# Attention on one core: the vector engine's output step moved ahead of the next step's score reduction

## The chip, the cores and the metric

The kernel runs on one NeuronCore of a Trainium2 chip. The metric is device time in microseconds (us) of one execution. The engines are called by the names of the profile: PE (TensorE, with its weight loads PEld), DVE (VectorE), ACT (ScalarE), POOL (GpSimd) and SP (the queue that issues most transfers).

## What is computed

Four residual blocks on x (4 x 512 tokens x 256), in float32: a "cond" part (attention in blocks 0, 1 and 3; a mixture of experts in block 2) and a feed-forward part. The three attentions have the same form; this is what matters of the first:

```python
sim = jnp.einsum('bhid,bjd->bhij', q, k)          # 16 heads of 64, k and v shared by the heads
sim = sim + bias                                  # a bias per head, row and column; a null key ahead
sim = jnp.where(causal_mask, neg, sim)
attn = jax.nn.softmax(sim, axis=-1)
out = jnp.einsum('bhij,bjd->bhid', attn, v)
```

Blocks 1 and 3 make q and k unit vectors and take their bias from a small network of the distance; the loop that follows is the same code for all three.

## The kernel before

Each attention runs as one static schedule in `attention` (L653). A step p handles one pair of heads i, one block of 128 query rows q (0 to 3) and one batch b; there are NP = 128 steps for each attention. The order is written out: for a head pair, first q = 0, 3 for each of the four batches, then q = 1, 2 for each. So a round of 16 steps has widths (128 x (q + 1) columns) 128, 512 four times and then 256, 384 four times. Four steps (B = 4) make a group G, which shares one PSUM tile `o_ps` for its outputs.

Each engine runs its own loop over p and the engines meet in semaphores. For step p:

- PE, `scores`: for the two heads of the pair, one mask matmul each (L863) into one of only three score tiles `s_ps`, then the score matmuls (L867). The tile of half-step k = 2p + hh is free once the vector engine has read half-step k - 3; this is the wait at L862. PE runs `scores` two steps ahead.
- DVE, `largest` (L762, one instruction for each head at L776, and a short read of its accumulator): reads the scores and the bias, writes their sum for ACT, and finds the row's largest value. It frees the score tile (`s_read`). It runs one step ahead, as `largest(p + 1)` in turn p.
- ACT, `exponentials` (L821). Then PE, `turn` (L879), transposes them, and DVE (`take_pt`, L784) or ACT (L833) copies the result from PSUM.
- PE, `values` (L902): multiplies with v into `o_ps`, four steps later. The first `values` of a group waits until the group before has been taken out of `o_ps` (`out_ready`, L899).
- DVE, `put_out` (L790, its instruction at L796): once a group, multiplies `o_ps` with the inverse sums and writes the output. It waits for the last `values` of the group (`pv_done`, L795).

PE's turn p is, in this order: `scores(p + 2)`, `turn(p - 1)`, once a group `turn_sums`, and `values(p - 4)`. When p is a multiple of four, the group that `put_out` takes ends with `values(p - 5)`, the last work of PE's turn p - 1. PE's very next work is `scores(p + 2)`, whose second mask matmul waits for the first half of `largest(p + 1)`:

```python
k = 2 * p + hh
if k >= 3:
    pe.wait_ge(s_read, k - 2)
```

Of the kernel before, what the change touches and what calls it, by code (L numbers as in the profile page):

```python
# [21 lines left out]
B, S, D = 4, 512, 256  # L22
# [630 lines left out]
def attention(nc, c, l, bias_of, causal_select):  # L653
# [7 lines left out]
    with ExitStack() as stack:  # L661
# [23 lines left out]
        def bias_ap(i, q, hh):  # L685

            return bias[i % 2][hh][:, P * (QT - 1 - q):S] if cosine else bias[i % 2][hh][q][:]

        def turn_of(p):

            return p + max(0, (p - 2) // B)

        def turn_of_sums(G):

            return min((B + 1) * G + B + 2, NP + G)
# [5 lines left out]
        def pt_and_turned(p):  # L701

            blocks = 2 * (steps[p][1] + 1)
            return pt[p % 4][:, 0:P * blocks].rearrange("p (c n s) -> p c n s", n=2, s=DH), turned_tile(turn_of(p), blocks)

        def group_ap(tile, G):

            i, q, b = steps[B * G]
            last_q = steps[B * G + 1][1]
            return tile[:, b:b + 2, q:last_q + 1:last_q - q, 2 * i:2 * i + 2]  # L710

        def taken_by_vector(p):

            return steps[p][1] == 0 or steps[p][2] % 2 == 1

        @block.sync
        def _(sp):
            if cosine:
                sp.wait_ge(c.bands_stored, 32)
            for i in range(HP):  # L720
                if i >= 2:
                    sp.wait_ge(s_read, 2 * ROUND * (i - 1))
                if cosine:
                    for hh in range(2):
                        sp.dma_start(bias[i % 2][hh][:], bias_of(i, hh)).then_inc(bias_loaded[i % 2][0], 16)
                else:
                    for q in ORDER:
                        for hh in range(2):
                            sp.dma_start(bias[i % 2][hh][q][:], bias_of(i, hh, q)).then_inc(bias_loaded[i % 2][q], 16)
# [30 lines left out]
        @block.vector  # L760
        def _(dve):
            def largest(p):  # L762
                i, q, b = steps[p]
                n = P * (q + 1)
                if b == 0:
                    if causal_select:
                        dve.wait_ge(bias_ready, 2 * (QT * i + ORDER.index(q) + 1))
                    elif p % ROUND == 0:
                        dve.wait_ge(bias_loaded[i % 2][0], 32 * (i // 2 + 1))
                for hh in range(2):  # L770
                    h = 2 * i + hh
                    dve.wait_ge(s_ready, 2 * p + hh + 1)
                    if p >= 4:
                        dve.wait_ge(p_ready, 2 * (p - 4) + hh + 1)

                    nc.vector.tensor_tensor_reduce(sc[p % 4][:, hh, 0:n], s_ps[(2 * p + hh) % 3][:, 0:n], bias_ap(i, q, hh), -1.0, c.nsn[:, b, q, h:h + 1],  # L776
                                                   ALU.add, ALU.min, nmax[:, b, q, h:h + 1]).then_inc(s_read, 1)

            def take_pt(p):
                e = turn_of(p)  # L780
                dve.wait_ge(turned, 2 * (e + 1))
                if p >= 4:
                    dve.wait_ge(pv_done, p - 3)
                nc.vector.tensor_copy(*pt_and_turned(p)).then_inc(t_copied[e % 2], 1)  # L784

            def invert(G):
                dve.wait_ge(sum_ready, G + 1)
                nc.vector.reciprocal(group_ap(rinv, G), group_ap(rsum, G)).then_inc(rinv_ready, 1)  # L788

            def put_out(G):  # L790
                i, q, b = steps[B * G]
                last_q = steps[B * G + 1][1]
                e = turn_of_sums(G)
                dve.wait_ge(t_copied[e % 2], e // 2 + 1)
                dve.wait_ge(pv_done, B * (G + 1))  # L795
                nc.vector.tensor_tensor(c.out_t[:, i, :].rearrange("p (b q s) -> p b q s", b=B, q=QT)[:, b:b + 2, q:last_q + 1:last_q - q, :],  # L796
                                        o_ps[:].rearrange("p (b q) s -> p b q s", q=2), rb_sb[:].rearrange("p (b q) s -> p b q s", q=2), ALU.mult).then_inc(out_ready, 1)

            largest(0)
            for p in range(NP + B + 1):  # L800
                if p + 1 < NP:
                    largest(p + 1)
                if p % B == 0 and p > B:
                    put_out(p // B - 2)
                if 2 <= p < NP + 2 and taken_by_vector(p - 2):
                    take_pt(p - 2)
                if p % B == 1 and p > B:
                    invert(p // B - 1)
            dve.wait_ge(out_ready, NG)
# [43 lines left out]
        def _(pe):  # L853
# [40 lines left out]
            def values(p):  # L894
                _, q, b = steps[p]
                e = turn_of(p)
                pe.wait_ge(t_copied[e % 2], e // 2 + 1)
                if p % B == 0 and p:
                    pe.wait_ge(out_ready, p // B)  # L899
                for kb in range(q + 1):  # L900
                    for hh in range(2):
                        last = nc.tensor.matmul(o_ps[DH * hh:DH * (hh + 1), p % B, :], c.v[:, QT * b + kb, :],  # L902
                                                pt[p % 4][:, P * ((q + 1) * hh + kb):P * ((q + 1) * hh + kb + 1)], start=(kb == 0), stop=(kb == q))
                last.then_inc(pv_done, 1)
# [1103 lines left out]
```

## Time and profile before

| | |
|---|---|
| median of 3 runs | 2651.82 us (2648.16 to 2652.84) |
| the profiled execution, its time | 2652.84 us |
| the profiled execution, its span (first to last instruction) | 2650.9 us |
| PE busy | 2092.1 us, 79% of the span |
| DVE busy | 1082.4 us, 41% |
| ACT busy | 953.6 us, 36% |
| POOL busy | 675.4 us, 25% |
| mean granted clock of TensorE | 0.887 of full speed |

The busy shares are averages over some ten stages. The three attention loops lie at about 146 to 410 us, 650 to 902 us and 1925 to 2179 us of the span. In a row of the timeline the first number is the start in us from the span's start, the second the time to the end of the row's last instruction; "x4" are four instructions merged; in brackets stands the idle time of the engine before the row and what ended it.

### The profile page before, as it was taken

To read this page: it belongs to the slowest core of one execution; us is meant where nothing else is said; L and a number is where in the kernel's file an instruction comes from. 1 tells how busy PE (TensorE), PEld (TensorE's weight loads), DVE (VectorE), ACT (ScalarE), POOL (GpSimd) and SP (SyncE) were. 2 spreads that over 40 slices of the span, in tenths; PEclk is the share of its full clock that TensorE was granted. 3 is DMA by queue.
4 is the path that set the end of the run, shared out by engine and by line. 5 is a ranking of instruction groups with operands and counts; after the bars stand their busy time and mean duration, and the time that the engine had idled before them with its cause. 6 is when DMAs were issued, how large, how long until landed. Compare 5 with 4: busy or idle time off the path is not lost. (4 is left out here: it accounts for less than half of the span.)

```text
span 2650.9 us, 46416 instructions
## 1 busy us (share of the span) xinstructions
PE 2092.1 (79%) x16286; PEld 1496.4 (56%) x16287; DVE 1082.4 (41%) x3083; ACT 953.6 (36%) x2531; POOL 675.4 (25%) x1062
## 2 busy tenths in 40 slices
PE   3989998787999883799758833966799989459990
PEld 2467775654777663476545623853477766426660
DVE  5358772364878421000043321116477761211112
ACT  0268881055887400112112310213578860012220
POOL 1112211275111114300144253026711111230005
PEclk8899999998999995899958965988899999679995
DMA  2021106000000002223222341430000000611113
GB/s 71 17 61 42 42 22 220 15 6 17 18 18 18 19 0 96 71 95 117 78 64 84 104 148 48 159 128 9 16 18 18 18 20 1 213 67 46 46 36 101
DMA packets 105965, 158.31 MB, mean 60 GB/s; under 512 B 14586, under 2 KB 74896, under 8 KB 105772
## 3 DMA queue, kind: packets, MB, share of 16 engines
q1 hardware_dynamic: 89196, 112.77, 13.3%
q0 software_dynamic: 16576, 42.99, 4.8%
q8 instruction: 119, 1.95, 0.3%
q14 instruction: 74, 0.61, 0.1%
HBM read 120.53 MB, written 47.27 MB: 63 GB/s over the span
## 5 line engine op out<-in xcount | busy, mean ns | idle before, releaser
L821 ACT ACTIVATE att_pr<-all_h,att_nmax 128x128 f32<-128x128 f32 (+3 forms) x768 | 423.6, 554 | 159.5 <-DVE att_nmax L776 159.5
L776 DVE CUSTOM_DVE_ANT_0 all_h<-att_s_ps,att_bias,mem_nsn 128x128 f32<-128x128 f32 (+3 forms) x768 | 387.7, 542 | 174.4 <-PE att_s_ps L867 125.7
L902 PE MATMUL att_o_ps<-att_pt,mem_v 128*64 128x128 f32 x3840 | 293.2, 282 | 17.1 <-DVE mem_qt L796 17.1
L867 PE MATMUL att_s_ps<-mem_kt,mem_qt 64*128 64x128 f32 (+3 forms) x1536 | 300.1, 452 | 0.0
L879 PEld LDWEIGHTS att_t_ps<-all_ident,att_pr 64*128 64x128 f32 x3840 | 195.8, 139 | 76.3 <-issue 22.8
L902 PEld LDWEIGHTS att_o_ps<-att_pt,mem_v 128*64 128x64 f32 x3840 | 203.3, 136 | 44.5 <-issue 22.0
L879 PE MATMUL att_t_ps<-all_ident,att_pr 64*128 64x64 f32 x3840 | 190.6, 222 | 1.9 <-ACT att_pt L833 1.9
L756 POOL COPY att_rexp<-att_rinv 128x512 f32<-128x512 f32 x96 | 58.5, 609 | 523.1 <-DVE att_rinv L788 523.1
L1022 PE MATMUL out_y_ps<-out_wo,mem_qt 128*128 128x256 f32 x768 | 178.3, 385 | 8.9 <-ACT out_pn_t L970 8.9
L784 DVE COPY att_pt<-att_t_ps 128x256 f32<-128x256 f32 (+2 forms) x240 | 176.6, 737 | 0.0
L1469 PE MATMUL exp_f_h_ps<-exp_f_xs_t,cw_f_w 128*128 128x512 f32 (+1 forms) x512 | 171.5, 494 | 1.5 <-DVE exp_f_xs_t L1506 1.5
L1481 PE MATMUL exp_f_y_ps<-cw_f_w,exp_f_hid 128*128 128x256 f32 x768 | 168.4, 379 | 0.0
L1022 PEld LDWEIGHTS out_y_ps<-out_wo,mem_qt 128*128 128x128 f32 x768 | 142.0, 190 | 41.4 <-issue 18.1
L863 PE MATMUL att_s_ps<-mem_kmask,all_ones_b 64*128 64x128 bf16 (+3 forms) x768 | 145.0, 311 | 21.3 <-DVE att_nmax L776 16.9
L1481 PEld LDWEIGHTS exp_f_y_ps<-cw_f_w,exp_f_hid 128*128 128x128 f32 x768 | 144.8, 190 | 19.5 <-issue 0.5
L1533 ACT ACTIVATE exp_f_hid<-exp_f_h_ps 128x512 f32<-128x512 f32 (+1 forms) x128 | 62.3, 490 | 243.1 <-PE exp_f_h_ps L1469 243.1
L821 ACT ACTIVATION_READ_ACCUMULATOR att_pr<-all_h,att_nmax 128x1 f32 x768 | 145.2, 189 | 0.0
L1469 PEld LDWEIGHTS exp_f_h_ps<-exp_f_xs_t,cw_f_w 128*128 128x128 f32 x512 | 99.1, 194 | 68.1 <-issue 60.7
L867 PEld LDWEIGHTS att_s_ps<-mem_kt,mem_qt 64*128 64x128 f32 x1536 | 136.6, 194 | 1.2
L591 PE MATMUL in_q_ps<-in_wq,all_xt 128*128 128x512 f32 x256 | 119.6, 612 | 2.8 <-ACT all_xt L490 2.8
L833 ACT ACTIVATE att_pt<-att_t_ps 128x1024 f32<-128x1024 f32 (+1 forms) x144 | 114.5, 795 | 9.1 <-PE att_t_ps L879 9.0
L1695 DVE COPY til_f_xs_t<-til_f_x_ps 128x256 f32<-128x256 f32 x40 | 17.0, 424 | 226.2 <-PE til_f_x_ps L1619 226.2
(310 smaller groups left out, 3098.7 us busy)
## 6 DMA issues: line engine op xcount, KB each, us to landing
cw_f_w<-in_L_ffn_w_dram SPq DMA_DIRECT2D x16, 1024.0 KB, 8.7
cw_f_w<-in_L_ffn_W_dram SPq DMA_DIRECT2D x16, 1024.0 KB, 8.2
band<-rev SPq DMA_DIRECT2D x2, 4096.0 KB, 27.0
att_bias<-band SPq DMA_DIRECT2D x32, 256.0 KB, 3.0
til_c_xs<-sorted SPq DMA_DIRECT2D x40, 128.0 KB, 2.1
expert<-til_c_ys POOLq DMA_DIRECT2D x40, 128.0 KB, 2.0
til_f_xs<-sorted SPq DMA_DIRECT2D x40, 128.0 KB, 2.0
expert<-til_f_ys POOLq DMA_DIRECT2D x40, 128.0 KB, 2.0
```

What stands on the lines that cost most here:

```text
L591: last = nc.tensor.matmul(q_ps[t % 2][:, n, :], c.xt[:, k, P * t:P * (t + 1)], wq[:, k, S * n:S * (n + 1)], start=(k == 0), stop=(k == KD ...
L776: nc.vector.tensor_tensor_reduce(sc[p % 4][:, hh, 0:n], s_ps[(2 * p + hh) % 3][:, 0:n], bias_ap(i, q, hh), -1.0, c.nsn[:, b, q, h:h + 1], ...
L784: nc.vector.tensor_copy(*pt_and_turned(p)).then_inc(t_copied[e % 2], 1)
L821: nc.scalar.activation(pr[p % 4][:, hh, 0:n], sc[p % 4][:, hh, 0:n], ACT.Exp, scale=-1.0, bias=nmax[:, b, q, h:h + 1], accum_out=rsum[:, b ...
L833: nc.scalar.activation(*pt_and_turned(p), ACT.Copy).then_inc(t_copied[e % 2], 1)
L863: nc.tensor.matmul(s_ps[k % 3][:, 0:n], c.ones_b[d, :], c.kmask[d, b, 0:n], start=True, stop=False)
L867: nc.tensor.matmul(s_ps[k % 3][:, 0:n], c.qt[d, i, tok], c.kt[d, b, 0:n], start=False, stop=True).then_inc(s_ready, 1)
L879: last = nc.tensor.transpose(t_ps[e % 2][:, n, (q + 1) * hh + kb, :], pr[p % 4][d, hh, P * kb:P * (kb + 1)], c.ident[d, d])
L902: last = nc.tensor.matmul(o_ps[DH * hh:DH * (hh + 1), p % B, :], c.v[:, QT * b + kb, :], pt[p % 4][:, P * ((q + 1) * hh + kb):P * ((q + 1) ...
L1022: nc.tensor.matmul(y_ps[b % 2][:, q, :], c.out_t[:, p, S * b + P * q:S * b + P * (q + 1)], wo[:, p, :], start=(p == 0), stop=False)
L1469: last = nc.tensor.matmul(h_ps[f % 4][:, 0:cap], w1_sb[n][:, k, P * f:P * (f + 1)], xs_t[n][:, k, :], start=(k == 0), stop=(k == KD - 1))
L1481: last = nc.tensor.matmul(y_ps[(YT * n + t // 2) % 2][:, t % 2, :], hid[n][:, f, P * t:P * (t + 1)], w2_sb[n][:, f, :], start=(f == 0), st ...
```

## The change

In the vector engine's loop `put_out` is moved from behind `largest(p + 1)` to ahead of it. Nothing else changes: the same instructions with the same waits, in another order on one engine. The order changes only in turns p that are multiples of four above four.

```diff
@@ -798,10 +798,10 @@
             largest(0)
             for p in range(NP + B + 1):
+                if p % B == 0 and p > B:
+                    put_out(p // B - 2)
                 if p + 1 < NP:
                     largest(p + 1)
-                if p % B == 0 and p > B:
-                    put_out(p // B - 2)
                 if 2 <= p < NP + 2 and taken_by_vector(p - 2):
                     take_pt(p - 2)
```

## Rows read from the trace of the kernel before

**Rows 1.** Busy time by stretch, inside the first attention; the first line names the columns.

```profile
core 0: us, PE busy (x) PEld busy (x) DVE busy (x) ACT busy (x) POOL busy (x), PEclk, DMA share, GB/s
170.00:400.00 230.00, 224.28 (x3266) 170.14 (x3264) 183.08 (x597) 183.82 (x571) 47.61 (x172) 1.00 0.12 37
```

**Rows 2.** Groups by line: busy us, mean ns, idle before and its releaser.

```profile
L902 PE MATMUL att_o_ps<-att_pt,mem_v 128*64 128x128 f32 x3840 | 293.2, 282 | 17.1 <-DVE mem_qt L796 17.1
L796 DVE TENSOR_TENSOR mem_qt<-att_o_ps,att_rb_sb 128x512 f32<-128x512 f32 x96 | 66.1, 689 | 22.5 <-PE att_o_ps L902 21.5
```

**Rows 3.** Timeline of DVE, second attention, a turn with p % 16 = 0.

```profile
770.27 0.75 DVE L776 CUSTOM_DVE_ANT_0 all_h<-att_s_ps,att_bias,mem_nsn 128x512 f32<-128x512 f32 x1 [1.66 <-PE att_s_ps L867]
770.95 0.75 DVE L776 CUSTOM_DVE_ANT_0 all_h<-att_s_ps,att_bias,mem_nsn 128x512 f32<-128x512 f32 x1
...
771.62 0.69 DVE L796 TENSOR_TENSOR mem_qt<-att_o_ps,att_rb_sb 128x512 f32<-128x512 f32 x1
772.22 0.68 DVE L784 COPY att_pt<-att_t_ps 128x512 f32<-128x512 f32 x1
772.82 0.34 DVE L776 CUSTOM_DVE_ANT_0 all_h<-att_s_ps,att_bias,mem_nsn 128x128 f32<-128x128 f32 x1
```

**Rows 4.** Timeline of PE around the same turn, and the mask pair at 777.20.

```profile
770.41 0.88 PE L902 MATMUL att_o_ps<-att_pt,mem_v 128*64 128x128 f32 x12
771.22 0.23 PE L863 MATMUL att_s_ps<-mem_kmask,all_ones_b 64*128 64x128 bf16 x2
771.29 0.44 PE L867 MATMUL att_s_ps<-mem_kt,mem_qt 64*128 64x128 f32 x4
772.45 0.66 PE L902 MATMUL att_o_ps<-att_pt,mem_v 128*64 128x128 f32 x8 [0.36 <-DVE mem_qt L796]
773.04 0.57 PE L863 MATMUL att_s_ps<-mem_kmask,all_ones_b 64*128 64x512 bf16 x2
...
777.20 0.39 PE L863 MATMUL att_s_ps<-mem_kmask,all_ones_b 64*128 64x512 bf16 x2
```

**Rows 5.** Timeline of DVE, a turn with p % 16 = 12.

```profile
793.80 0.62 DVE L776 CUSTOM_DVE_ANT_0 all_h<-att_s_ps,att_bias,mem_nsn 128x384 f32<-128x384 f32 x1 [1.01 <-PE att_s_ps L867]
794.34 0.61 DVE L776 CUSTOM_DVE_ANT_0 all_h<-att_s_ps,att_bias,mem_nsn 128x384 f32<-128x384 f32 x1
...
795.15 0.69 DVE L796 TENSOR_TENSOR mem_qt<-att_o_ps,att_rb_sb 128x512 f32<-128x512 f32 x1 [0.18 <-PE att_o_ps L902]
795.76 0.68 DVE L784 COPY att_pt<-att_t_ps 128x512 f32<-128x512 f32 x1
796.36 0.47 DVE L776 CUSTOM_DVE_ANT_0 all_h<-att_s_ps,att_bias,mem_nsn 128x256 f32<-128x256 f32 x1
796.75 0.08 DVE L776 DVE_READ_ACCUMULATOR2_ANT att_nmax<- 128x1 f32 x1
```

**Rows 6.** Timeline of PE, same turn; 788.82 follows a turn with p % 16 = 8.

```profile
788.82 0.48 PE L863 MATMUL att_s_ps<-mem_kmask,all_ones_b 64*128 64x384 bf16 x2
...
792.78 0.34 PE L863 MATMUL att_s_ps<-mem_kmask,all_ones_b 64*128 64x384 bf16 x2
...
793.94 1.09 PE L902 MATMUL att_o_ps<-att_pt,mem_v 128*64 128x128 f32 x16
794.96 0.28 PE L863 MATMUL att_s_ps<-mem_kmask,all_ones_b 64*128 64x256 bf16 x2
```

**Rows 7.** Timeline of PE's weight loads: the wait inside a mask pair.

```profile
796.89 0.09 PEld L863 LDWEIGHTS att_s_ps<-mem_kmask,all_ones_b 64*128 64x128 bf16 x1 [0.23 <-DVE att_nmax L776]
```

**Rows 8.** Timeline of ACT, three steps after the turn of rows 3.

```profile
775.18 0.72 ACT L821 ACTIVATE att_pr<-all_h,att_nmax 128x512 f32<-128x512 f32 x1 [1.10 <-DVE att_nmax L776]
```

**Rows 9.** Clock: two stretches (columns as in rows 1) and PE's timeline in them.

```profile
150.00:155.00 5.00, 4.27 (x16) 1.95 (x15) 2.06 (x8) 2.66 (x10) 1.07 (x4) 0.50 0.91 273
1850.00:1860.00 10.00, 8.41 (x41) 5.16 (x40) 7.62 (x13) 7.42 (x9) 9.67 (x8) 1.00 0.00 0
...
1857.55 0.66 PE L582 MATMUL in_x_ps<-all_ident,in_kdup 128*128 128x128 f32 x4 [1.59 <-DVE in_kdup L434]
```

## The prediction

> **What bounds the kernel now.** I first read the busy table of the page. It says PE 79% and DVE 41% over the span, but these are averages over many stages, so the next view was the busy time in stretches that lie wholly inside an attention loop. There PE is busy 224.28 of 230 us (97.5%) in the first loop, at the full granted clock, while DVE and ACT are at 80% [rows 1]. The other two loops repeat it. So in the three loops PE is the bound, it has some 2% of idle time, and what makes PE stand still there lengthens the kernel. DVE's own idle time costs nothing by itself, but DVE's order matters wherever PE waits for it.
>
> Then I read the groups by line for the two instructions that the moved step joins. PE's `values` waited 17.1 us in all for `put_out` to empty `o_ps`; `put_out` waited 21.5 us for `values` [rows 2]. The first number is all that the change can remove. Last I read the timelines of DVE and PE side by side over one round of 16 steps, for turns p that are multiples of four. The reader is to see one thing in them: DVE could start `largest(p + 1)` well before PE ended `values(p - 5)` (770.27 against 770.41 + 0.88 = 771.29 [rows 3, 4]; 793.80 against 793.94 + 1.09 = 795.03 [rows 5, 6]).
>
> **What the change does, part by part.** It adds and removes no instruction and no DMA. On DVE, `put_out` now comes first and its wait for `values(p - 5)` stands at the head of the queue. Queued behind it is `largest(p + 1)`, whose scores are there already. PE waits for that: right after `values(p - 5)` its first mask matmul of `scores(p + 2)` can go, but the second needs the score tile that the first half of `largest(p + 1)` frees, and PE's queue behind it holds everything else. So the work that used to lie under PE's `turn(p - 2)` and `values(p - 5)` comes to lie in series with PE.
>
> How many turns: p = 8, 12, ..., 124 have both steps, 30 in each attention, 90 in all. Of these, 42 have p % 16 = 0 or 4 (`largest` 512 wide) and 48 have p % 16 = 8 or 12 (384 wide).
>
> *512 wide* [rows 3, 4]. `values(p - 5)` ends at 771.29. From PE's end to `put_out`'s start I take 0.12 us, the distance of 795.03 and 795.15 in rows 5 and 6, where `put_out` did wait for PE. So `put_out` starts at 771.41. The next DVE instruction follows 0.60 later (771.62 to 772.22): the first half of `largest` starts at 772.01. It takes 0.68 to the next start (770.27 to 770.95) and 0.08 for the accumulator's read [rows 5], so it is done at 772.77. From there to PE's weight load I take 0.06 us (796.75 + 0.08 = 796.83 to 796.89 [rows 5, 7]): PE goes on at 772.83, where before it went on at 771.22. The stall is 1.61 us. Less 0.07, the start of the first mask matmul, which still goes ahead (771.22 to 771.29), and less 0.36, the wait of `values(p - 4)` for `put_out`, which is gone: 1.18 us.
>
> Next, what is late then. PE reached its following mask pair at 773.04, which took 0.57 where an unhindered pair of this width takes 0.39 [rows 4]: it waited there about 0.18 for the first half of `largest(p + 2)`. In the new order DVE has one `put_out`, two halves of `largest` and one copy to do from 771.41: 0.60 + 2 x 0.68 + 0.60 = 2.56, so `largest(p + 2)` starts at 773.97 instead of 772.82, 1.15 us later. PE arrives there at 773.04 + 1.18 = 774.22. The old restart at that point was at 773.04 + 0.18 = 773.22, and DVE frees the tile 1.15 later than it did, at 774.37, so that PE waits again and the net loss is 1.15 us. The kind with p % 16 = 4, whose copy is shorter and whose rows are not shown, can only be less bound by DVE; I take 1.1 for both.
>
> *384 wide* [rows 5, 6]. `values` ends at 795.03, `put_out` starts at 795.15 as before, the first half of `largest` at 795.76 and is done 0.54 + 0.08 later, at 796.38; PE goes on at 796.44 instead of 794.96. Stall 1.48, less the same 0.07 for the first mask matmul: 1.41. Here `values(p - 4)` had no wait that could be saved. In the following mask pair the weight load of the second half waited for DVE until 796.89 [rows 7], while an unhindered pair of this width takes 0.34 in all (792.78 [rows 6]). In the new order DVE is done with that tile at 795.76 + 2 x 0.54 + 0.60 + 0.39 + 0.08 = 797.91, PE goes on at 797.97: 1.08 us late. After a turn with p % 16 = 8 the pair at 788.82 took 0.48, so only 0.14 of the 1.41 comes back: 1.27. The mean of the two is 1.18.
>
> Sum: 42 x 1.1 + 48 x 1.18 = 46 + 57 = 103 us.
>
> What else is late: ACT's exponentials of step p + 1 start some 1.5 us later, but ACT then has 1.10 us of idle [rows 8] and PE itself is 1.1 us later when it wants them, so nothing is added. POOL's and SP's queues are not touched; the bias loads have a whole round. If this cover were gone, ACT's lateness would cost up to 1.5 - 1.1 = 0.4 us a turn, 36 us.
>
> The bounds. Below: DVE itself is 1.15 and 1.09 us later after the three instructions (773.97 against 772.82; 795.76 + 1.08 = 796.84 against 795.76), and PE can't stay ahead of that; I take 1.0 for what the two kinds without rows may have less: 90 us. Above: nothing comes back at the following pair: 42 x (1.61 - 0.36) + 48 x 1.48 = 124 us.
>
> **The clock.** The new gaps leave PE busy about 85% of the loop in gaps of 1.5 us. In the preparation of the third attention PE stood still 1.59 us in one piece and was busy 84% of ten microseconds, and the granted clock stayed 1.00 [rows 9]. So I charge nothing. The Trainium skill, page "TensorE: Matmul & The Clock Gate", section "A second HAM failure mode: psum-queue depth-cycling", says otherwise: short idle times between groups of matmuls that cycle through PSUM can make the clock swing between its two levels. By that rule the time would be the third rival's, about 2890; by the rows it is 2756.
>
> **The rivals.**
>
> *Order is free.* If DVE lagged so far behind PE that `values(p - 5)` had ended before DVE was ready for `largest(p + 1)`, the swap would cost only 0.6 us of DVE time that has cover, and the time stays 2652. It decides from a lag of 771.41 - 770.27 = 1.14 us more than now [rows 3]. Against it: DVE is idle 1.66 and 1.01 us before that instruction [rows 3, 5]. 3%.
>
> *Faster, by the wait removed.* `values(p - 4)` no longer waits for `put_out`: 17.1 us less [rows 2], 2652.8 - 17.1 = 2636. It needs PE to reach `values(p - 4)` without the first half of `largest(p + 1)`, thus a fourth free score tile. Against it: three tiles and a wait already visible at the second mask matmul [rows 7]. 2%.
>
> *The clock falls.* The engine has been at the lower of its two levels inside a loop: 0.50 in the first microseconds of the first attention, with DMA busy and PE waiting more [rows 9]. If one step's PE work after each stall, 773.04 - 771.22 - 0.36 = 1.46 us [rows 4], ran at half speed, this adds 90 x 1.46 = 131: 2652.8 + 103 + 131 = about 2887. 6%.
>
> *Caught up later.* PE might win part of the loss back within the group, from waits now hidden in busy records. If half came back: 2652.8 + 51 = 2704. Against it: PE's visible idle is 2% of the loop and nearly all of it is the wait I have already counted. 6%.
>
> **How the numbers follow.** The forecast (a loss of 90 to 124 us) has 83%. On the profiled execution's own time, 2652.84 us (span 2650.9 and 1.94 around it), the sum gives 2756; that execution is 1.0 us above the median of the runs, so the forecast for the median is 2755. The range for 8 in 10 goes from the lower bound, 2742, with 4 us for a loss partly caught up, to the upper one, 2776, with 6 us for late exponentials: 2738 to 2782. A change under 0.2% (5 us) can't be told from none. Faster 2%, the same 3%, slower 95%.
>
> **What the profile of the changed kernel would show.** Right: PE's busy share in the loops down from 97.5% to about 85%, clock still 1.00; each loop some 34 us longer; a gap of about 1.4 us at L863 with DVE `att_nmax` as releaser once a group; the wait of `values` for `put_out` gone; DVE's idle time before L796, 21.5 us before, up to some 2.4 to 2.8 us a turn (1.66 + 1.14, and 1.01 + 1.35), well over 200 us, because the wait that stood before `largest` moves there too. Wrong: gaps much shorter than 1.4 us, a clock below 1.00 in the loops, other lines waiting longer, or loops of the same length.

## The result and the profile after

The changed kernel takes 2761.71 us (median of 4 runs, 2750.25 to 2762.75) against 2652.33 us for the kernel before (4 runs, 2648.16 to 2657.65): ratio 1.0401, 95% interval 1.0368 to 1.0435. Forecast was 2755, range 2738 to 2782. The profiled execution took 2748.6 us (span 2746.9), 13 us less than the median, so below I compare the three loops with each other rather than whole spans.

The first view is the span of one line: how often `put_out`'s instruction ran inside the second attention (x32), its shortest, median and longest ns, and the time from the first to the last. Here is the kernel before, then the changed one.

```profile
L796 DVE TENSOR_TENSOR mem_qt<-att_o_ps,att_rb_sb x32: 683/691/692, 661.4 to 901.7; 128x512 f32<-128x512 f32 x32
```

```profile
L796 DVE TENSOR_TENSOR mem_qt<-att_o_ps,att_rb_sb x32: 691/692/693, 696.0 to 971.1; 128x512 f32<-128x512 f32 x32
```

901.7 - 661.4 = 240.3 us became 971.1 - 696.0 = 275.1. The same view gives for the three attentions 240.9, 240.3 and 240.2 before and 278.1, 275.1 and 275.0 after: 106.8 us more in all. The rest of the execution is the same work as before; in this one execution it was 11 us shorter, in the profiled execution of the repeated run below (2762.57 us) it was within 2 us of before. The forecast had 34 us a loop.

Busy time inside the second loop, columns as in rows 1, and the groups by line that answer to rows 2, all of the changed kernel, and last the group of the mask matmuls (L863) in the kernel before:

```profile
700.00:930.00 230.00, 198.07 (x2870) 146.48 (x2870) 157.92 (x522) 162.69 (x500) 30.81 (x104) 1.00 0.05 16
```

```profile
L902 PE MATMUL att_o_ps<-att_pt,mem_v 128*64 128x128 f32 x3840 | 294.4, 283 | 1.3 <-DVE mem_qt L796 1.3
L863 PE MATMUL att_s_ps<-mem_kmask,all_ones_b 64*128 64x128 bf16 (+3 forms) x768 | 153.1, 311 | 136.2 <-DVE att_nmax L776 131.8
...
L796 DVE TENSOR_TENSOR mem_qt<-att_o_ps,att_rb_sb 128x512 f32<-128x512 f32 x96 | 66.4, 692 | 246.6 <-PE att_o_ps L902 246.6
```

```profile
L863 PE MATMUL att_s_ps<-mem_kmask,all_ones_b 64*128 64x128 bf16 (+3 forms) x768 | 145.0, 311 | 21.3 <-DVE att_nmax L776 16.9 <-PEq L88 4.3
```

PE is busy 198.07 of 230 us, 86% instead of 97.5% [rows 1]. The wait of `values` for `put_out` went from 17.1 to 1.3 us [rows 2]; in its place PE stands before the mask matmul for 131.8 us, released by `largest`, where it stood 16.9 before. These two and the longer records of the mask matmuls (153.1 against 145.0 us) make 114.9 - 15.8 + 8.1 = 107.2 us, which is the 106.8 of the loops within 0.4. DVE waits 246.6 us before `put_out` where it waited 21.5 [rows 2]: its idle time from ahead of `largest` moved there too.

The timelines show one such turn. First DVE of the changed kernel in the second loop, a turn of the kind of rows 3 and, in the last two lines, one of the kind of rows 5.

```profile
786.19 0.69 DVE L796 TENSOR_TENSOR mem_qt<-att_o_ps,att_rb_sb 128x512 f32<-128x512 f32 x1 [2.79 <-PE att_o_ps L902]
786.79 0.74 DVE L776 CUSTOM_DVE_ANT_0 all_h<-att_s_ps,att_bias,mem_nsn 128x512 f32<-128x512 f32 x1
787.46 0.08 DVE L776 DVE_READ_ACCUMULATOR2_ANT att_nmax<- 128x1 f32 x1
...
813.42 0.69 DVE L796 TENSOR_TENSOR mem_qt<-att_o_ps,att_rb_sb 128x512 f32<-128x512 f32 x1 [2.35 <-PE att_o_ps L902]
814.03 0.61 DVE L776 CUSTOM_DVE_ANT_0 all_h<-att_s_ps,att_bias,mem_nsn 128x384 f32<-128x384 f32 x1
```

And PE in the same two turns:

```profile
785.19 0.88 PE L902 MATMUL att_o_ps<-att_pt,mem_v 128*64 128x128 f32 x12
786.00 0.23 PE L863 MATMUL att_s_ps<-mem_kmask,all_ones_b 64*128 64x128 bf16 x1
787.60 0.23 PE L863 MATMUL att_s_ps<-mem_kmask,all_ones_b 64*128 64x128 bf16 x1 [1.37 <-DVE att_nmax L776]
...
788.40 0.66 PE L902 MATMUL att_o_ps<-att_pt,mem_v 128*64 128x128 f32 x8
789.00 0.54 PE L863 MATMUL att_s_ps<-mem_kmask,all_ones_b 64*128 64x512 bf16 x2
...
812.21 1.09 PE L902 MATMUL att_o_ps<-att_pt,mem_v 128*64 128x128 f32 x16
813.23 0.28 PE L863 MATMUL att_s_ps<-mem_kmask,all_ones_b 64*128 64x256 bf16 x1
814.70 0.28 PE L863 MATMUL att_s_ps<-mem_kmask,all_ones_b 64*128 64x256 bf16 x1 [1.19 <-DVE att_nmax L776]
```

`values` ends at 785.19 + 0.88 = 786.07. `put_out` starts 0.12 us later. `largest` follows, is done at 787.46 + 0.08 = 787.54, and PE goes on at 787.60, 1.53 us after it ended `values`. Only the first mask matmul, which lay ahead of the blocked one, ran meanwhile. In the second turn the same distance is 814.70 - 813.30 = 1.40 us. The wait at 788.40, 0.36 us in rows 4, is gone. The next mask pair ends at 789.54, 3.47 us after `values`; before, it ended at 773.61, 2.32 after 771.29 [rows 4]. The turn is 1.15 us longer.

### The profile page after: what moved, and what is told of

Read it like the earlier page. It is cut to its first block and busy times, and to the rows that moved or that the text cites. A ratio compares the mean times of both kernels' runs of the same rounds, so it can differ in the third digit from the quotient of the medians.

```text
span 2746.9 us, 46416 instructions
## 1 busy us (share of the span) xinstructions
PE 2089.1 (76%) x16286; PEld 1477.9 (54%) x16287; DVE 1079.4 (39%) x3083; ACT 956.2 (35%) x2531; POOL 675.3 (25%) x1062
## 5 line engine op out<-in xcount | busy, mean ns | idle before, releaser
L867 PE MATMUL att_s_ps<-mem_kt,mem_qt 64*128 64x128 f32 (+3 forms) x1536 | 299.0, 455 | 0.0
L863 PE MATMUL att_s_ps<-mem_kmask,all_ones_b 64*128 64x128 bf16 (+3 forms) x768 | 153.1, 311 | 136.2 <-DVE att_nmax L776 131.8
L879 PEld LDWEIGHTS att_t_ps<-all_ident,att_pr 64*128 64x128 f32 x3840 | 187.3, 139 | 86.9 <-issue 40.8
L863 PEld LDWEIGHTS att_s_ps<-mem_kmask,all_ones_b 64*128 64x128 bf16 x768 | 49.0, 93 | 224.9 <-DVE att_nmax L776 174.5
L796 DVE TENSOR_TENSOR mem_qt<-att_o_ps,att_rb_sb 128x512 f32<-128x512 f32 x96 | 66.4, 692 | 246.6 <-PE att_o_ps L902 246.6
L867 PEld LDWEIGHTS att_s_ps<-mem_kt,mem_qt 64*128 64x128 f32 x1536 | 136.3, 194 | 1.7
```

Of the source, the lines that this page charges most:

```text
L863: nc.tensor.matmul(s_ps[k % 3][:, 0:n], c.ones_b[d, :], c.kmask[d, b, 0:n], start=True, stop=False)
L867: nc.tensor.matmul(s_ps[k % 3][:, 0:n], c.qt[d, i, tok], c.kt[d, b, 0:n], start=False, stop=True).then_inc(s_ready, 1)
L879: last = nc.tensor.transpose(t_ps[e % 2][:, n, (q + 1) * hh + kb, :], pr[p % 4][d, hh, P * kb:P * (kb + 1)], c.ident[d, d])
```

## The experiments

Every ratio below is against the kernel before, run beside it; "a loop" is the distance from the first to the last `put_out` of one attention, as above.

**The change again.** The kernel is the changed one, unchanged.

> The changed kernel once more, unaltered, to see what its runs share and where they differ. In its first profile the three loops are 34.8, 34.8 and 37.2 us longer between the first and the last output step, and the 2.4 us more in the first loop lie at two places where the granted clock fell to 0.5 for 2 to 3 us right after a stall of PE. Theory: the order of the vector engine costs 34.8 us a loop, 104 in all, in every execution; the rest of the measured 109 us is such short falls of the clock, whose number differs from run to run. Then this profile has loops of at least 34.8 us more, and where one has more, a stretch of clock below 1.00 in it, about 1.3 us for each fall; the median is near 2761. Rival: the spread of the runs has to do with other stages; then all loops have exactly 34.8 us more and no clock below 1.00.

Measured: 2760.45 us (2756.05 to 2764.85), ratio 1.0406 (1.0389 to 1.0423). The loops took 278.1, 278.2 and 276.4 us. The first execution had two that took 275.1 and 275.0, so some loops have up to 3 us more. The timeline of PE in this run's second loop shows where:

```profile
751.88 0.23 PE L863 MATMUL att_s_ps<-mem_kmask,all_ones_b 64*128 64x128 bf16 x1 [1.37 <-DVE att_nmax L776]
...
753.50 2.10 PE L867 MATMUL att_s_ps<-mem_kt,mem_qt 64*128 64x512 f32 x4
```

```profile
754.00:756.00 2.00, 2.00 (x10) 1.18 (x9) 1.21 (x3) 0.28 (x2) 0.78 (x2) 0.50 0.05 12
```

Four score matmuls took 2.10 us; they take 1.02 elsewhere. The granted clock there (seventh column, second fence) is 0.50, the lower level of 1.2 GHz. The first loop of the first execution has the same, at 186 us (stretches of 2 us, then PE's timeline):

```profile
184.00:186.00 2.00, 1.64 (x28) 1.35 (x29) 2.00 (x8) 1.64 (x5) 0.00 (x0) 1.00 0.57 190
186.00:188.00 2.00, 2.00 (x10) 1.30 (x8) 1.29 (x5) 0.76 (x4) 0.84 (x3) 0.54 0.03 8
188.00:190.00 2.00, 2.00 (x23) 1.55 (x23) 1.58 (x5) 1.39 (x4) 0.63 (x3) 0.61 0.00 0
190.00:192.00 2.00, 2.00 (x40) 1.55 (x38) 0.63 (x4) 1.53 (x5) 0.20 (x1) 1.00 0.02 4
```

```profile
184.36 0.23 PE L863 MATMUL att_s_ps<-mem_kmask,all_ones_b 64*128 64x128 bf16 x1 [1.37 <-DVE att_nmax L776]
...
185.98 2.03 PE L867 MATMUL att_s_ps<-mem_kt,mem_qt 64*128 64x512 f32 x4
...
191.62 1.02 PE L867 MATMUL att_s_ps<-mem_kt,mem_qt 64*128 64x512 f32 x4
```

Over the two stretches from 186 to 190 the clock column loses 2 x 0.46 + 2 x 0.39 = 1.7 us of full clock. In all loops of the first profiled execution there are two such falls, in this one five. A loop of the changed kernel without a fall is 34.8 us longer than before (275.1 and 275.0 against 240.3 and 240.2). Beyond that the two falls cost 278.1 - 240.9 - 34.8 = 2.4 us, and the five 2.4 + 3.1 + 1.4 = 6.9, so 1.2 and 1.4 us each. Each came right behind a stall of 1.37 us with 512-wide scores after it, but most of the 42 such stalls in an execution had no fall.

**Only the 384-wide turns, and only the 512-wide ones.** The kernel before, with `put_out` early in turns p % 16 = 8 and 12; in the second kernel, with `(0, 4)`.

```diff
             for p in range(NP + B + 1):
+                early = p % 16 in (8, 12)
+                if p % B == 0 and p > B and early:
+                    put_out(p // B - 2)
                 if p + 1 < NP:
                     largest(p + 1)
-                if p % B == 0 and p > B:
+                if p % B == 0 and p > B and not early:
                     put_out(p // B - 2)
```

> The moved order only in turns with p % 16 = 8 or 12, 48 of the 90, where the score reduction is 384 wide. Theory: each of them costs by itself what the sum says, 1.18 us, so 48 x 1.18 = 57 us more than before: about 2709. Rival: the cost comes from the ring of three score tiles being thrown out of step once and staying so, whichever turn does it; then half of the turns cost nearly all of the 109 us, 2740 or more. Second rival: these turns, where no old wait of values is saved, carry nearly all; the same number, 2740 or more, but then the other half costs nearly nothing.

> The complement: the moved order only in turns with p % 16 = 0 or 4, 42 of the 90, where the reduction is 512 wide. Theory: 42 x 1.1 = 46 us more than before, about 2698, and the two halves add up to the whole. Rival (out of step once): 2740 or more here too. Second rival (the other half carries it all): about 2655.

Measured, 384 wide: 2710.03 us (2709.98 to 2712.46), ratio 1.0221 (1.0206 to 1.0235). The loops grew by 19.8, 19.7 and 19.6 us, 59 in all over 48 turns: 1.23 a turn (forecast 1.18). There is no clock fall in them. 512 wide: 2702.5 us (2695.94 to 2711.07), 1.0191 (1.0170 to 1.0212). The loop without a clock fall grew by 15.1 us; over its 14 turns that is 1.08 a turn (forecast 1.1). The others, with two falls between them, grew by 16.2 and 16.6. Together 48 x 1.23 + 42 x 1.08 = 104.4, and the changed kernel has 3 x 34.8 = 104.4 in loops at full clock. So the two kinds of turn add up and neither helps nor hurts the other.

**`put_out` between the two halves of `largest`.** From the kernel before:

```diff
                 if p + 1 < NP:
-                    largest(p + 1)
+                    largest(p + 1, (0,))
                 if p % B == 0 and p > B:
                     put_out(p // B - 2)
+                if p + 1 < NP:
+                    largest(p + 1, (1,))
```

> The output step is put between the two halves of the score reduction: first half, output step, second half. Theory: what PE needs right after values(p - 5) is the tile freed by the FIRST half, so the stall of 1.4 us at the second mask matmul is gone, although the output step's wait for PE still stands ahead of the second half. What remains is that the vector engine is some 0.47 us (512 wide) to 0.54 us (384 wide) later at the next score reduction, where PE already waited: about 0.5 x 90 = 45 us, so about 2697. Rival: any wait for PE at the head of the vector engine's queue costs the full amount, because the second half and the copy behind it are late by the same 1.1 us: 2750 to 2760. Second rival: the lateness at the next reduction is hidden: 2645 to 2655.

Measured: 2693.24 us (2688.47 to 2698.5), ratio 1.0153 (1.0135 to 1.0170); loops +13.6, +14.2 and +14.1, thus 42 in all, 0.47 us a turn instead of 1.16. PE has the tile for its first mask pair in time, and waits in the next pair, 0.35 us in the turn below, because DVE comes late to that step's scores. Its DVE, then its PE (the mask matmul is at L865 here):

```profile
709.06 0.69 DVE L796 TENSOR_TENSOR mem_qt<-att_o_ps,att_rb_sb 128x512 f32<-128x512 f32 x1 [0.60 <-PE att_o_ps L904]
709.67 0.61 DVE L776 CUSTOM_DVE_ANT_0 all_h<-att_s_ps,att_bias,mem_nsn 128x384 f32<-128x384 f32 x1
```

```profile
708.87 0.28 PE L865 MATMUL att_s_ps<-mem_kmask,all_ones_b 64*128 64x256 bf16 x2
...
710.39 0.33 PE L865 MATMUL att_s_ps<-mem_kmask,all_ones_b 64*128 64x384 bf16 x1
711.08 0.33 PE L865 MATMUL att_s_ps<-mem_kmask,all_ones_b 64*128 64x384 bf16 x1 [0.35 <-DVE att_nmax L776]
```

The mask pair at 708.87, the one that is split in the changed kernel, has no idle time ahead of its second matmul. More than half of the loss hangs on that one tile.

**Other work for PE ahead of the wait.** If PE's stall is what the change costs, `turn(p - 1)` put ahead of `scores(p + 2)` on PE should fill part of it. I gave this order to the changed kernel and, as its control, to the kernel before:

```diff
             for p in range(NP + 4):
-                if p + 2 < NP:
-                    scores(p + 2)
                 if 1 <= p <= NP:
                     turn(p - 1)
+                if p + 2 < NP:
+                    scores(p + 2)
```

> The changed kernel, with PE's own order changed too: in each of PE's turns the transposes, turn(p - 1), go ahead of scores(p + 2). Theory: the vector engine's lateness becomes PE's loss only because PE runs in order and scores(p + 2) stands right behind values(p - 5); with 12 or 16 transposes in between (0.47 to 0.6 us) a part of the stall is filled with work that PE has to do anyway. Per turn 0.33 to 0.6 us come back, on average 0.45, x 90 = 40 us: about 2720. Rival: the loss is set by the vector engine's own chain (wait, output step, reduction, copy), which PE's order does not touch: 2755 to 2762.

> The control for the run above: the same order of PE with the vector engine's order of before. Theory: no stall to fill; only the wait of values(p - 4) for the output step grows, since PE comes to it 0.3 us sooner after scores(p + 1): 42 x 0.3 = 13 us more, about 2665. Rival: putting the transposes first is a gain by itself, whatever the vector engine does; then this is faster than before by the same 40 us, about 2612.

Both missed. The changed kernel with it took 2801.13 us (2797.63 to 2803.5), ratio 1.0553 (1.0534 to 1.0572); the kernel before with it 2714.18 us (2711.13 to 2719.27), 1.0228 (1.0209 to 1.0248). The groups of waits of the two between 700 and 930 us (waiting instruction, releaser: us in all, times, longest), the changed kernel first:

```profile
PE att_s_ps L863 <- DVE att_nmax L776: 18.8, 24, 1.0
...
PE att_t_ps L879 <- ACT att_pt L833: 13.5, 24, 0.6
```

```profile
PE att_t_ps L879 <- ACT att_pt L833: 15.0, 27, 0.6
...
PE att_o_ps L902 <- DVE mem_qt L796: 6.9, 14, 0.6
```

In both, PE comes to `turn` before ACT has copied the transpose tile that it needs, once a group: 15.0 us in this stretch of the second kernel, and 0.6 in the same stretch of the kernel before. Over three loops of 261 us that makes, as an estimate, 49 us. This wait had been covered by the scores ahead of it; I had priced the reordering of PE as nearly free, and it costs 62 us on its own, the three loops of the second kernel against 721.4. What the pair still tells is its difference: the loops of the first are 288.8 us, those of the second 261.7, 261.0 and 261.0, 83 us in all where the change costs 104 in the usual order. The longest stall for `largest` is 1.0 instead of 1.37 us. I read this as some 21 us of the stall filled by the added work, 0.23 a turn, for the 62 that the order costs; the pair doesn't show the two apart from each other.

**A shorter `put_out`.** The changed kernel, where `put_out` takes one of the group's two batches; it leaves out half of each attention's output.

```diff
-  ...[:, b:b + 2, ...], o_ps..., rb_sb..., ALU.mult)
+  ...[:, b:b + 1, ...], o_ps...[:, 0:1], rb_sb...[:, 0:1], ALU.mult)
```

> The changed kernel with an output step of half the width: it writes the outputs of only one of the two batches of each group and leaves the others out. The wait for PE in front of it is untouched. Theory: the loss is the sum wait + output step + first half of the reduction in series with PE, so a step that holds the vector engine 0.33 us instead of 0.60 gives back 0.27 in each of 90 turns, 24 us: about 2737. Rival: only the place of the wait counts and the length of the step is hidden: about 2760.

Measured: 2730.81 us (2729.18 to 2732.72), ratio 1.0291 (1.0273 to 1.0309). DVE of it:

```profile
781.15 0.42 DVE L796 TENSOR_TENSOR mem_qt<-att_o_ps,att_rb_sb 128x256 f32<-128x256 f32 x1 [2.79 <-PE att_o_ps L902]
781.49 0.74 DVE L776 CUSTOM_DVE_ANT_0 all_h<-att_s_ps,att_bias,mem_nsn 128x512 f32<-128x512 f32 x1
```

`largest` follows 0.34 us after `put_out`'s start instead of 0.60, 0.26 earlier. PE's longest stall is 1.1 us, and each loop is 266.8 us, 8.3 less than 275.1: 8.3 / 30 = 0.28 us a turn. The duration of `put_out` passes through to PE one to one. No clock fall is in these loops.

**The same `put_out` twice.** The changed kernel, with a second identical instruction behind the first.

```diff
+                <the same instruction>.then_inc(twice, 1)
+                dve.wait_ge(twice, G + 1)
                 <the same instruction>.then_inc(out_ready, 1)
```

> The changed kernel with the output step done twice, the second after the first has ended. Theory for the order: 0.75 us more in series in each of 90 turns, 68 us, about 2828. Theory for the clock: in the two profiles of the changed kernel the granted clock fell to 0.5 for some 2.5 us two and five times, each time after a stall of 1.37 us and never after the shorter ones of 1.19 us, and each fall cost 1.4 us; with stalls of 2.1 and 1.9 us it should fall in more than 20 of the 90 turns, 28 us or more on top: 2855 or more, and a mean clock in the loops visibly below 1.00. Rival: the falls have nothing to do with the length of the stall; then there are again up to five of them and the time is 2828 to 2835.

Measured: 2878.07 us (2871.97 to 2881.11), ratio 1.0842 (1.0820 to 1.0865); loops 317.2, 313.6 and 311.9, 221 us more than before. Its second loop as one stretch, then its PE (mask matmul at L867):

```profile
737.00:1050.00 313.00, 250.67 (x3411) 184.58 (x3411) 211.70 (x645) 189.95 (x583) 36.31 (x122) 0.94 0.04 12
```

```profile
771.04 0.23 PE L867 MATMUL att_s_ps<-mem_kmask,all_ones_b 64*128 64x128 bf16 x1 [2.10 <-DVE att_nmax L777]
...
780.67 0.28 PE L867 MATMUL att_s_ps<-mem_kmask,all_ones_b 64*128 64x256 bf16 x1 [1.91 <-DVE att_nmax L777]
```

The stalls are 0.73 and 0.72 us longer than in the changed kernel, 90 x 0.73 = 66 us. With the 104 of the order that makes 170. I put the remaining 51 down to the clock, which is 0.94 over this loop. The three loops lose 58 us of full clock, in 13, 11 and 10 falls of 1.7 us. 51 / 34 = 1.5 us a fall, near the 1.4 found above. With the longer stalls falls are common.

PE is also busy less of the time here, 80% of the loop. That the mean busy share alone doesn't bring the falls is seen in the changed kernel with `turn` ahead of `scores`, whose longest stall for `largest` is 1.0 us. Its second loop is busy 85%, as the changed kernel's is when taken whole (234.82 of 275 us), and its three loops have no fall:

```profile
712.00:1000.00 288.00, 243.38 (x3402) 162.30 (x3400) 189.28 (x614) 187.78 (x583) 36.28 (x122) 1.00 0.04 13
```

**`put_out` later, behind the copy.** From the kernel before, the move in the other direction:

```diff
-                if p % B == 0 and p > B:
-                    put_out(p // B - 2)
                 if 2 <= p < NP + 2 and taken_by_vector(p - 2):
                     take_pt(p - 2)
+                if p % B == 0 and p > B:
+                    put_out(p // B - 2)
```

> The opposite move: in the kernel before, the output step goes one place later, behind the copy. Theory: what counts is which of PE's two waits each place feeds. At p % 16 = 0 and 4 the output step ends 0.60 and 0.33 us later and the wait of values(p - 4), 0.36 us, grows by as much: 21 x 0.60 + 21 x 0.33 = 20 us. At p % 16 = 8 there is slack for it, at 12 the 0.2 us lost at values and the 0.27 us won at the next reduction cancel. About 2670. Rival: later is better, as earlier was worse, because the reduction is all that matters: 2640 or less.

Measured: 2668.83 us (2662.69 to 2670.39), ratio 1.0063 (1.0045 to 1.0081); loops +4.3, +3.6 and +3.6. Here `values` is the one that waits, for 13.6 us between 665 and 905, where the kernel before has 5.5 (its group of waits):

```profile
PE att_o_ps L902 <- DVE mem_qt L796: 13.6, 22, 1.0
```

The best place for `put_out` among the four tried is the old one.

**Fewer copies on DVE.** PE's remaining wait in the kernel before is for a late DVE. The rule that says which copies DVE takes is changed, so that ACT takes 16 more in each attention:

```diff
-            return steps[p][1] == 0 or steps[p][2] % 2 == 1
+            return steps[p][1] == 0 or steps[p][2] % 2 == 1 and steps[p][1] != 1
```

> The kernel before, with one more kind of copy moved from the vector engine to ACT: the copies for q = 1 of the odd batches, which stand right behind the output step in turns with p % 16 = 0 or 12. Theory: the same chain read in the other direction. In the kernel before PE already waits 0.18 and 0.31 us at the mask pair after these turns, because output step and copy stand ahead of the next reduction; without the 0.60 us copy this wait is gone: 21 x 0.18 + 24 x 0.3 = 11 us, about 2641. Rival: ACT, which gets 1.0 us of work more in a round of 31.5, delivers its exponentials late and PE waits at the transposes instead: 2655 or more.

Measured: 2635.83 us (2634.13 to 2647.82), ratio 0.9943 (0.9923 to 0.9963), a little faster than the kernel before; loops 237.4, 236.6 and 236.6, 10.8 us less in all, against 11 expected. The ratio stands for some 15 us; what it has beyond the 10.8 lies outside these stretches, and no row ties it to the edit. Its PE:

```profile
762.51 0.66 PE L902 MATMUL att_o_ps<-att_pt,mem_v 128*64 128x128 f32 x8 [0.36 <-DVE mem_qt L796]
763.10 0.39 PE L863 MATMUL att_s_ps<-mem_kmask,all_ones_b 64*128 64x512 bf16 x2
```

The mask pair behind `values` takes 0.39 us where it took 0.57 [rows 4]: the wait inside it is gone, and the 0.36 for `put_out` stays.

A step further, where ACT also takes the copies of q = 0 with odd b:

```diff
-            return steps[p][1] == 0 or steps[p][2] % 2 == 1
+            return steps[p][1] == 0 and steps[p][2] % 2 == 0 or steps[p][2] % 2 == 1 and steps[p][1] > 1
```

> One step further than the last version: ACT takes the copies behind all four kinds of output step (q = 0 and q = 1 of the odd batches). Theory: the waits of 0.13 and 0.14 us at the mask pair after the turns with p % 16 = 4 and 8 go too: 45 x 0.13 = 6 us below 2636, about 2630. Rival: ACT has only 0.31 us of idle before the exponentials of the step after p % 16 = 4, the small copy takes about that, and further copies make its exponentials late: 2636 or more.

Measured: 2638.96 us (2635.52 to 2642.42), ratio 0.9948 (0.9929 to 0.9966). The loops are 2.1 us shorter each (235.2, 234.5, 234.4), but the whole isn't measurably shorter than with the smaller move.

## Why the prediction was right, and where it was not

*What bounds the kernel.* Right. PE's time in the three loops is where the change landed: +106.8 us there, nothing elsewhere that shows in both profiled executions.

*The stall.* Right within 0.01 us. Forecast from the end of `values` to PE's restart: 772.83 - 771.29 = 1.54 and 1.41; measured 1.53 and 1.40. Its parts held too: 0.12 from PE to DVE, 0.60 for `put_out`, 0.06 back to PE. The shorter `put_out` (0.26 off, 0.28 back) shows that these are terms in series.

*The credits.* Right. The wait of `values` fell from 17.1 to 1.3 us, and the catching up at the following mask pair is as small as taken: 1.15 us are left in the turn shown, 1.15 was worked out before I took 1.1. Over all turns, 1.08 and 1.23 us against 1.1 and 1.18.

*The sum.* 103 us forecast for the order; 104.4 measured in loops at full clock. One round of 16 steps shows it as well: 813.42 less 777.28, the `put_out` one round earlier, is 36.14 us, against 31.51 before, 4.63 more where 2 x 1.1 + 1.27 + 1.08 = 4.55 was forecast.

*The clock: "So I charge nothing."* Wrong, and it is the step that failed: this term was put at nothing. The clock did fall, two times in one profiled execution and five in the other, for 2.4 and 6.9 us, and a clock below 1.00 in the loops was one of the signs that I had named for being wrong. Between 2755 and 2761.71 lie 6.7 us: 1.4 are in the sum, and falls of this number can hold the rest. So can the other stages, which were 11 us shorter in one profiled execution and about as before in the other; the execution at the median has no profile, so the split of these 6.7 us isn't shown. My ground was one gap of 1.59 us at a clock of 1.00 in another stage [rows 9], which didn't carry over to 42 gaps of 1.37 us in a row of busy turns. My rival was wrong in size: it had a fall after all 90 stalls. Its price for one, 1.46 us, was near the measured 1.4. The Trainium skill, page "TensorE: Matmul & The Clock Gate", section "A second HAM failure mode: psum-queue depth-cycling", which describes a clock swinging when short idle times recur between groups of matmuls, was borne out in kind, with few falls here and, with stalls of about 2 us, 34.

*The rivals.* "Order is free" fell with the stall itself. "Faster, by the wait removed" got its 16 us and lost 120 beside them. "Caught up later" fell: at full clock nothing beyond the counted credits came back. Late exponentials, for which I kept 6 us in the range, were not seen: the wait of `turn` for ACT was 1.7 us in all and 1.9 before.

*Still open.* Why most stalls of 1.37 us leave the clock alone and some don't; no run separates them. With `put_out` twice the ten falls of the third loop begin 30.5 to 31 us apart, one to about three stalls, some at a 1.91 us stall and some at a 2.10 us one; so the kind of turn alone doesn't decide it.

## What to carry to other kernels

In a loop where one engine is the bound, look at what its very next instruction needs, and let no helper engine put a wait for the bound engine's latest work ahead of that: the price is the whole chain there and back (0.12 + 0.60 + 0.68 + 0.08 + 0.06 us here) less what still runs ahead, and it can be read from rows before the change is built. A wait that shows little (17 us for `put_out`) can be the cheap side of a trade, so work out what becomes late before you remove it. If the helper is a little late, give it less work (16 copies for each attention moved to an engine with idle time took 10.8 us off the loops) rather than another order.

## What the runs showed of the hardware

- In the changed kernel's loops, where PE was 86% busy, the granted clock fell from 2.4 to 1.2 GHz two and five times, only behind stalls of 1.37 us, and each fall lost 1.7 us of full clock and 1.2 to 1.4 us of time. Turns with stalls of 1.19 us (384 wide alone) and kernels with longest stalls of 1.0 and 1.1 us had none in the profiled executions. With stalls of 2.10 and 1.91 us there were 34 in 90 turns.
- The signal from one engine to the next was the same in both turns shown of the changed kernel: 0.12 us from PE's recorded end to DVE's start, 0.06 us from the end of DVE's accumulator read to PE's restart.
- A DVE instruction that waits for nothing starts some 0.08 us before the recorded end of the one before: `put_out` is recorded with 0.69 us and costs 0.60, and with half the data 0.42 and 0.34.
